# Attention value products: four heads of 32 columns side by side, softmax denominators summed apart

## The diff under test

The value products take 32 stationary columns, the values of one head alone. The four heads of a group are taken side by side, key tile by key tile, each into its own 32 partitions of one PSUM bank, `ps_num`. The score tiles are put in the same order. The columns of ones are gone from `v_st`. For the denominators GpSimd adds the four probability tiles of each head, three additions of 128x512 a head into the new buffer `p_sum`, and a product of each sum with 32 columns of ones goes into a second bank, `ps_den`, in step 5 of the next group. The exponential that reuses a buffer of `p_f` now waits for the value product and for the addition that read it. VectorE adds the own value while it reads the numerators from PSUM, for four heads at once, and adds the denominators of four heads at once; the four copies of ScalarE and the addition of GpSimd that did this are gone.

```diff
...
     TILES = HG * C
-    PAIR = 2 * C
-    BURST = 4
-    FLIGHT = 2 * BURST
+    FLIGHT = 2 * HG
+    SUMS = HG * (C - 1)
     KM = 3 * DH + 1
...
         before.close()
-        v_st = sb1("v_st", [P, C, H, 2 * DH])
+        v_st = sb1("v_st", [P, C, S])
+        p_sum = sb1("p_sum", [P, HG, S])
         v2 = sb1("v2", [P, 4, S])
...
-        def head_of(i):
-
-            return 2 * (i // PAIR) + i % 2
-
-        def keys_of(i):
-
-            return (i % PAIR) // 2
+        def sums_of(G, t, j):
+
+            return SUMS * G + HG * (t - 1) + j + 1
...
         ps_out = ps_score + ps_max
+        ps_num, ps_den = ps_av
...
                     wait(sp, k_lo_made, G + 1)
-                wait(sp, score_mm, TILES * (G - 2) + PAIR * (j // 2 + 1) - 1 + j % 2)
+                wait(sp, score_mm, TILES * (G - 2) + HG * (C - 1) + j + 1)
                 if c < 2:
...
-            def add_own(b, c):
-
-                G, r = C * b + c, c % 2
-                pool.wait_ge(num_made, HG * (G + 1))
-                pool.wait_ge(ov_made, G + 1)
-                pool.tensor_tensor(num[:, r], num[:, r], v2[:, c], ALU.add).then_inc(joined, 1)
+            def add_probabilities(b, g, t, j):
+
+                G = C * b + g
+                pool.wait_ge(p_made, TILES * G + HG * t + j + 1)
+                now = p_f[:, (HG * t + j) % FLIGHT]
+                if t == 1:
+                    wait(pool, den_mm, HG * (G - 1) + j + 1)
+                    pool.tensor_tensor(p_sum[:, j], p_f[:, j], now, ALU.add).then_inc(sum_made, 1)
+                else:
+                    pool.wait_ge(sum_made, sums_of(G, t - 1, j))
+                    pool.tensor_tensor(p_sum[:, j], p_sum[:, j], now, ALU.add).then_inc(sum_made, 1)
...
                                 in_low(b + 1, j)
-                        if i == 6:
+                        if i == 3:
                             own_value(b, g)
-                        if i == 7 and not (first and g == 0):
-                            add_own(*after(b, g, -1))
+                        if i >= HG:
+                            add_probabilities(b, g, i // HG, i % HG)
             batches(pool, batch)
-            add_own(B - 1, C - 1)
...
                 wait(act, av_mm, C * TILES * b)
-                act.copy(v_st[:, t, :, 0:DH],
-                         ps_proj[1 - t % 2][:, :].rearrange("p (h d) -> p h d", d=DH)).then_inc(v_made, 1)
+                act.copy(v_st[:, t], ps_proj[1 - t % 2][:, :]).then_inc(v_made, 1)
...
                 wait(act, av_mm, T - FLIGHT + 1)
+                t, j = i // HG, i % HG
+                if t < 2:
+                    wait(act, sum_made, sums_of(C * b + g - 1, t + 2, j))
+                else:
+                    act.wait_ge(sum_made, sums_of(C * b + g, 1, j))
                 act.activation(p_f[:, i % FLIGHT], ps_score[i % 2][:, :], ACT.Exp, scale=SCALE).then_inc(p_made, 1)
-
-            def attended(b, g, j):
-
-                act.wait_ge(av_mm, TILES * (C * b + g) + PAIR * (j // 2 + 1))
-                if j == 0:
-                    wait(act, attn_stored[g % 2], DMA * (2 * b + g // 2))
-                act.copy(num[DH * j:DH * (j + 1), g % 2],
-                         ps_av[j // 2][2 * DH * (j % 2):2 * DH * (j % 2) + DH, :]).then_inc(num_made, 1)
...
                             v_out(b, i - 2)
-                        if i in (3, 4) and not (first and g == 0):
-                            attended(*after(b, g, -1), i - 1)
                         if not last:
...
                             maxima(*nxt)
-                        if i in (12, 13):
-                            attended(b, g, i - 12)
                         if last:
...
-            def head(b, g, j):
+            def numerator(b, g):
                 G = C * b + g
-                rows = slice(DH * j, DH * (j + 1))
                 dve.wait_ge(ov_made, G + 1)
-                dve.wait_ge(num_made, HG * G + j + 1)
-                dve.tensor_tensor(den[rows, g % 2], ps_av[j // 2][2 * DH * (j % 2) + DH:2 * DH * (j % 2 + 1), :],
-                                  den[rows, g % 2], ALU.add).then_inc(den_made, 1)
+                dve.wait_ge(av_mm, TILES * (G + 1))
+                wait(dve, attn_stored[g % 2], DMA * (2 * b + g // 2))
+                dve.tensor_tensor(num[:, g % 2], ps_num[:, :], v2[:, g], ALU.add).then_inc(num_made, 1)
+
+            def denominator(b, g):
+
+                G = C * b + g
+                dve.wait_ge(ov_made, G + 1)
+                dve.wait_ge(den_mm, HG * (G + 1))
+                dve.tensor_tensor(den[:, g % 2], ps_den[:, :], den[:, g % 2], ALU.add).then_inc(den_made, 1)
...
                 G, r = C * b + g, g % 2
-                dve.wait_ge(den_made, HG * (G + 1))
+                dve.wait_ge(den_made, G + 1)
                 at = slice(S // 4 * n, S // 4 * (n + 1))
...
                 dve.wait_ge(rden_made, 4 * (G + 1))
-                dve.wait_ge(joined, G + 1)
+                dve.wait_ge(num_made, G + 1)
                 dve.tensor_tensor(num[:, r], num[:, r], den[:, r], ALU.mult).then_inc(attn_made, 1)
...
                             qk_low(*nxt)
-                        if i in (4, 5) and started:
-                            head(*after(b, g, -1), i - 2)
+                        if i == 3 and started:
+                            numerator(*after(b, g, -1))
+                        if i == 7 and started:
+                            denominator(*after(b, g, -1))
                         if not last:
...
                             qk(*nxt2)
-                        if i in (13, 14):
-                            head(b, g, i - 13)
                         if i == 14 and started:
...
-                T, r, j, t = TILES * (C * b + g) + i, g % 2, head_of(i), keys_of(i)
+                T, r, j, t = TILES * (C * b + g) + i, g % 2, i % HG, i // HG
                 if i == 0:
...
-            def value_tile(b, g, i):
-
-                G, j, t = C * b + g, head_of(i), keys_of(i)
-                if g == 0 and j == 0:
+            def value_burst(b, g, t):
+
+                G = C * b + g
+                if g == 0:
                     pe.wait_ge(v_made, C * b + t + 1)
                 if t == 0:
-                    wait(pe, den_made, HG * (G - 1) + j + 1)
-                pe.wait_ge(p_made, TILES * G + i + 1)
-                at = 2 * DH * (j % 2)
-                pe.matmul(ps_av[j // 2][at:at + 2 * DH, :], v_st[:, t, HG * g + j, :], p_f[:, i % FLIGHT],
-                          start=(t == 0), stop=(t == C - 1)).then_inc(av_mm, 1)
-
-            def value_burst(b, g, q):
-
-                for i in range(BURST * q, BURST * (q + 1)):
-                    value_tile(b, g, i)
+                    wait(pe, num_made, G)
+                for j in range(HG):
+                    i, at = HG * t + j, slice(DH * j, DH * (j + 1))
+                    pe.wait_ge(p_made, TILES * G + i + 1)
+                    pe.matmul(ps_num[at, :], v_st[:, t, P * g + DH * j:P * g + DH * (j + 1)], p_f[:, i % FLIGHT],
+                              start=(t == 0), stop=(t == C - 1)).then_inc(av_mm, 1)
+
+            def denominators(b, g):
+
+                G = C * b + g
+                wait(pe, den_made, G)
+                for j in range(HG):
+                    pe.wait_ge(sum_made, sums_of(G, C - 1, j))
+                    pe.matmul(ps_den[DH * j:DH * (j + 1), :], ones[:, :], p_sum[:, j],
+                              start=True, stop=True).then_inc(den_mm, 1)
...
                         if i == 1 and not (first and g == 0):
-                            value_burst(*after(b, g, -1), TILES // BURST - 1)
-                        if i > 1 and i % BURST == 1:
-                            value_burst(b, g, i // BURST - 1)
+                            value_burst(*after(b, g, -1), C - 1)
+                        if i > 1 and i % HG == 1:
+                            value_burst(b, g, i // HG - 1)
+                        if i == HG + 1 and not (first and g == 0):
+                            denominators(*after(b, g, -1))
                         if g == 0 and not first and 1 <= i < 1 + C:
...
             batches(pe, batch)
-            value_burst(B - 1, C - 1, TILES // BURST - 1)
+            value_burst(B - 1, C - 1, C - 1)
+            denominators(B - 1, C - 1)
...
```

More of the change, by code:

```diff
@@ L120, in cond_resid_program @@
         spread = sb1("spread", [KE, P], F32R)
+        ones = sb1("ones", [P, DH])
         bias = sb1("bias", [P, 3, C])
@@ L174, in cond_resid_program @@
         zeros_made = sem("zeros_made")
-        v_ones_made = sem("v_ones_made")
+        den_ones_made = sem("den_ones_made")
         ones_made = [sem(f"ones_made{r}") for r in range(2)]
@@ L197, in cond_resid_program @@
         ov_made = sem("ov_made")
+        sum_made, den_mm = sem("sum_made"), sem("den_mm")
         den_made, num_made = sem("den_made"), sem("num_made")
-        joined, rden_made = sem("joined"), sem("rden_made")
+        rden_made = sem("rden_made")
         attn_made = sem("attn_made")
```

(17 more changed lines are left out.)

## The computation

```python
q = (query @ Wq + bq)                     # 16 heads of DH = 32
k, v = key @ Wk + bk, value @ Wv + bv     # for seq1 (x) and seq2
score_prev = einsum('bhqd,bhkd->bhqk', q, k[:, :, :l1]) * SCALE    # masked by length
score_self = (q * k[:, :, l1:]).sum(-1, keepdims=True) * SCALE
weights = softmax(concatenate([score_prev, score_self], -1), axis=-1)
attn = einsum('bhqk,bhkd->bhqd', weights[..., :-1], v[:, :, :l1])
attn = attn + weights[..., -1:] * v[:, :, l1:]
x = x + (attn @ Wo + bo)
h = gelu(x @ W1 + b1)
x = x + concatenate([h @ W2 + b2, h @ We[index] + be[index]], axis=-1)
```

## The kernel as it stood

| | |
|---|---|
| median of 3 executions | 1981.19 us (1977.24 to 1981.42) |
| the profiled execution | 1981.18 us, span 1979.3 us |
| TensorE, products (PE) | busy 1909.4 us, 96% of the span |
| TensorE, weight loads (PEld) | busy 1329.4 us, 67% |
| VectorE (DVE) | 976.5 us, 49% |
| ScalarE (ACT) | 825.8 us, 42% |
| GpSimd (POOL) | 178.6 us, 9% |
| mean granted TensorE clock | 0.984 of full speed |
| value products | 1024 records, 255.5 us busy, mean 620 ns of one |

### One profiled run, no edit

How to read it: one execution, slowest core, us unless ns; L and a number is a source line. 1 busy time by engine, 2 the same in 40 slices (tenths; PEclk the granted TensorE clock), 3 DMA queues, 4 the chain that set the end, 5 groups by cost and what they waited for, 6 DMA issues and landing times.

```text
span 1979.3 us, 25912 instructions
## 1 busy us (share of the span) xinstructions
PE 1909.4 (96%) x8032; PEld 1329.4 (67%) x8032; DVE 976.5 (49%) x1437; ACT 825.8 (42%) x1418; POOL 178.6 (9%) x140
## 2 busy tenths in 40 slices
PE   6999999999999999999999799999999999999997
PEld 5655655656556556556565368888888888888886
DVE  4576585675775775866756663323232323232311
ACT  3354455454454544554544544232323232323222
POOL 3021030030120210300200100000000000000000
PEclk8999999999999999999999879999999999999999
DMA  6151243332331512432321432221212121212111
GB/s 139 33 113 43 68 84 77 60 80 53 76 79 38 117 38 65 90 76 59 75 59 43 142 100 80 35 52 31 54 29 56 27 58 25 60 23 62 21 27 22
DMA packets 337243, 122.15 MB, mean 62 GB/s; under 512 B 285642, under 2 KB 304074, under 8 KB 337170
## 3 DMA queue, kind: packets, MB, share of 16 engines
q1 hardware_dynamic: 336658, 120.83, 28.4%
q10 hardware_dynamic: 512, 0.53, 0.2%
HBM read 53.63 MB, written 16.79 MB: 36 GB/s over the span
## 4 chain that ended last, share of the span: by engine, by line
PE 88%; DVE 5%; issue 3%; SPq 2%; ACT 1%; DMA 1%; POOL 0%; DVEq 0%; ACTq 0%
PE ps_proj L1109 17%; PE ps_av L1185 11%; PE ps_max L1139 6%; PE ps_av L1061 6%; PE ps_av L1063 6%; PE ps_av L1062 6%; PE ps_score L1173 6%; PE ps_proj L1061 3%; PE ps_max L1063 3%; PE ps_score L1063 3%; PE ps_max L1062 3%; PE ps_score L1062 3%; PE ps_score L1061 3%; PE ps_max L1061 3%; PE ps_proj L1062 3%; PE ps_proj L1063 3%
## 5 line engine op out<-in xcount | busy, mean ns | idle before, releaser
L618 ACT ACTIVATE p_f<-ps_score 128x512 f32<-128x512 f32 x512 | 305.2, 598 | 457.4 <-PE ps_score L1173 439.5
L838 DVE TENSOR_REDUCE m_col<-ps_max 128x1 f32<-128x512 f32 x512 | 332.3, 685 | 258.3 <-PE ps_max L1139 257.0
L994 DVE TENSOR_TENSOR h_lo<-h_f,h_hi 128x512 fp32r<-128x512 f32 x128 | 88.3, 690 | 481.2 <-ACT h_hi L729 481.1
L1185 PE MATMUL ps_av<-p_f,v_st 128*64 128x512 f32 x1024 | 255.5, 620 | 0.0
L1173 PE MATMUL ps_score<-stacks 99*128 99x512 f32 x512 | 216.6, 425 | 10.2 <-ACT p_f L618 10.2
L1109 PE MATMUL ps_proj<-in_hi,w_hi 128*128 128x512 f32 x512 | 208.4, 407 | 10.7 <-POOL in_lo L510 7.4
L1139 PE MATMUL ps_max<-stacks 97*128 97x512 f32 x512 | 185.9, 421 | 26.5 <-DVE m_col L838 19.2
L1109 PE MATMUL ps_proj<-in_lo,w_hi 128*128 128x512 f32 x512 | 207.6, 406 | 0.0
L1109 PE MATMUL ps_proj<-in_hi,w_lo 128*128 128x512 f32 x512 | 207.2, 405 | 0.0
L1061 PE MATMUL ps_av<-y_hi,w_hi 128*128 128x512 f32 x512 | 199.4, 390 | 1.5 <-DVE y_lo L990 1.5
L1063 PE MATMUL ps_av<-y_hi,w_lo 128*128 128x512 f32 x512 | 199.2, 389 | 0.0
(11 more groups left out here) (126 smaller groups left out, 2803.0 us busy)
## 6 DMA issues: line engine op xcount, KB each, us to landing
stacks<-parts SPq DMA_DIRECT2D x384, 128.0 KB
raw<-in_x_dram SPq DMA_DIRECT2D x128, 64.0 KB, 2.2
raw<-in_fside_BxSxS_dram SPq DMA_DIRECT2D x128, 64.0 KB, 2.2
attn_scratch<-num SPq DMA_DIRECT2D x32, 256.0 KB, 2.4
x_raw<-in_x_dram SPq DMA_DIRECT2D x128, 64.0 KB, 2.1
a_raw<-attn_scratch SPq DMA_DIRECT2D x32, 256.0 KB, 3.4
we_raw<-in_L_cond_We_dram SPq DMA_DIRECT2D x32, 256.0 KB, 2.8
out_dram<-z_t SPq DMA_DIRECT2D x128, 64.0 KB, 1.9
```

The lines of the kernel that those rows point to most:

```text
L618: act.activation(p_f[:, i % FLIGHT], ps_score[i % 2][:, :], ACT.Exp, scale=SCALE).then_inc(p_made, 1)
L838: dve.tensor_reduce(m_col[:, n % C, n // C:n // C + 1], ps_max[n % 2][:, :], AX.X, ALU.max).then_inc(max_made, 1)
L994: dve.tensor_tensor(h_lo[:, m % 2], h_f[:, :], f(h_hi[:, m % 2]), ALU.subtract).then_inc(h_lo_made, 1)
L1185: pe.matmul(ps_av[j // 2][at:at + 2 * DH, :], v_st[:, t, HG * g + j, :], p_f[:, i % FLIGHT], start=(t == 0), stop=(t == C - 1)).then_inc(a ...
```

## A guess before measuring

TensorE was taken to bound the attention stage, busy 32.44 of 34 us. From 1981 us: minus 104 (bursts), plus 34 (denominators), 13 (maxima waits) and 5 (additions' waits) gives 1929 us, range 1900 to 1965.

## Timing with the edit

Run time went down by 2.8%.

The kernel after the change took 1922.78 us (median of 4 executions, 1920.77 to 1924.15), beside 1980.49 us for the kernel before: a ratio of 0.9716, with a 95% interval of 0.9704 to 0.9727. That is 57.7 us less, where 52 us were forecast.

What follows compares the result with a forecast made beforehand.

Steps and rivals of the forecast that it cites:

- The burst: Attention stage, TensorE: four value products side by side take 1.05 us, 0.8 us off each of 128 bursts, 104 us.
- the rival: TensorE's value products: four narrow ones overlap no more than two, bursts stay 1.86 us, about 2040 us; slower: chance 0.14.
- The denominators' products: TensorE in the attention stage: the denominators add 32 bursts, costing 34 us.
- Waiting for the maxima: Steps 0 to 3, TensorE waiting for m_col: half of the step 1 burst's gain counted as lost, 13 us.
- GpSimd's additions: 12 additions a group, 15.5 us of some 34 us, fit beside in_lo; 5 us taken off for possible waits.
- The 1.4 us a group: VectorE in the attention stage: loses about 1.4 us of work a group.
- All sequences taken alike: Attention stage: 0.8 us saved on each of 128 bursts, 104 us, with no separate term for the last sequence.
- Net: Whole kernel: 1981 us falls to 1929 us, chance 0.83 for faster.

## Review

### Why the prediction was right in its result, and which step missed

The cause of the outcome is the number of value products that TensorE runs at once. Four 32-column products of four heads, each into its own 32 partitions, take 0.99 us as a burst, where four 64-column products took 1.86 us. With heads 2 and 3 sent to the partitions of heads 0 and 1, and nothing else of the change undone, the burst took 1.85 us and the kernel 2019.1 us instead of 1922.8 us. So the side-by-side placing is worth 96.3 us here, and without it the change is slower than the 1980.5 us of before.

The Trainium skill's page "TensorEngine Tiling (Array Packing)", section Tiling Modes, lists four tiles of 128 rows by 32 columns, which can load and multiply in parallel. By that rule a burst is half as long as with two tiles, and the trace agrees with 0.99 against 1.86 us.

- **The burst.** The prediction put it at 1.05 us, from the start-to-start time of short products with 128 moving columns (about 0.12 us a record). It measured 0.99 us; the rival, that narrow products would overlap no more than two do, did not come true.
- **The denominators' products.** It counted 34 us. Their bursts are 0.97 us, 31 us in all, but with these products left out the kernel took 1900.5 us, only 22.3 us less. A part is that the value burst ahead of them is 0.11 us shorter with them behind it, a part that without them TensorE waits longer for VectorE's row maxima (30.9 against 28.5 us); the rest is open.
- **Waiting for the maxima.** It counted 13 us as lost there, because a shorter burst would only make TensorE wait for VectorE's row maxima. That wait grew by 9.3 us, from 19.2 to 28.5 us in all, but hardly for this reason: without GpSimd's additions, and with the bursts just as short, it was 19.9 us.
- **GpSimd's additions: the step that missed.** GpSimd sums the probability tiles, 12 additions a group. The prediction said that they fit beside GpSimd's other work, and took 5 us off for them. The busy time did fit (78.37 of 127.5 us in a loop sequence). But without the additions and the waits on them the kernel took 1899.5 us, 23.3 us less. It asked only whether GpSimd had the time and whether others would wait for the sums, and not what GpSimd's work does to VectorE's: VectorE's operations with two operands in SBUF went from 692 to 1384 ns (num times den) and from 674 to 1402 ns (wo_lo, the low part of a weight), while those with an operand in PSUM stayed at 0.68 us. The 1.4 us a group, 45 us in all, that VectorE was to save shrank to 11.1 us of its busy time (976.5 to 965.4 us).
- **All sequences taken alike.** The prediction spread the gain over 128 bursts. The first seven sequences gave it (62.4 us), and the last one became 6.9 us longer. In its last two groups no projections are left for TensorE, it waits for the others, and VectorE and ScalarE also convert the next stage's weights. With the additions left out of this one sequence the kernel took 1911.7 us, 11.0 us less. With one conversion moved behind the last exponential it took 1917.4 us, 5.4 us less, which shows one link: slow VectorE, late reload of a buffer, ScalarE waiting 5.71 us in its own order ahead of an exponential that TensorE needs. With as many operations of GpSimd in this sequence, but no exponential waiting for one, it took 1917.1 us; since those operations also disturbed VectorE less, the share of contention and of waits in that sequence is not settled.
- **Net.** The total came out at 1922.8 us where 1929 us were forecast, closer than its terms, and in that there is luck. The bursts' gain less the wait for the maxima was forecast at 91 us and measured at 96.3 us; the denominators' products cost 22.3 us and not 34; the additions cost 23.3 us and not 5. These three, each measured by one change to the kernel after, leave 7.0 us of the 57.7 us that no run here assigns; ScalarE's four copies a group, which are gone, may have a part in it.

The Trainium skill's page "SBUF — State Buffer", section Who interferes with whom, says that a VectorE instruction with two SBUF inputs contends with a GpSimd instruction that reads SBUF, and that one with at most one SBUF input, outside the 2-port perf modes, does not. The rows agree: 1384 against 692 ns for two SBUF operands, 679 ns with one in PSUM.

### What to carry to other kernels

When several heads or batches share a product whose output has 32 rows, place four of them in four different groups of 32 output partitions and issue them one behind the other; the placement, not the narrow operand, makes the gain (96.3 us here), and it pays for one more small burst for the denominators (22.3 us). Before work is given to an idle GpSimd, list the VectorE operations that will run beside it and have both operands in SBUF, and count them at up to double. Look at the last pass of a loop by itself: what is bound by TensorE in the body is often bound by something else there.

### What was not expected of the hardware

Two products can begin before those ahead of them are done. In the kernel whose value products used two positions, two denominator products started at 504.92 us, ahead of the last records of the value burst at 505.34 us. Presumably they are the two whose positions the values left free, but the trace does not name positions. It gained little: the pair of bursts took 2.70 us instead of 2.82 us.

The granted clock took part in the end of the attention stage. Behind it come 64 one-column products with 128-column stationary operands. The stretches of these products and of the time ahead of them, of the kernel before and then of the kernel after (columns as in the stages above):

```profile
1154.00:1163.20 9.20, 9.20 (x66) 9.20 (x66) 2.78 (x4) 2.60 (x4) 1.27 (x1) 0.77 0.64 174
...
1100.00:1151.60 51.60, 40.35 (x107) 13.18 (x106) 36.16 (x52) 31.82 (x60) 3.82 (x3) 0.74 0.37 118
```

```profile
1034.00:1093.20 59.20, 39.26 (x135) 11.57 (x135) 44.10 (x49) 28.48 (x53) 35.84 (x25) 0.67 0.35 105
1093.20:1106.90 13.70, 13.70 (x66) 13.70 (x65) 1.57 (x3) 0.83 (x1) 0.00 (x0) 0.50 0.37 97
```

They took 9.2 us at a granted clock of 0.77 before, and 13.7 us at 0.50, the lower level of 1.2 GHz, after the change, where TensorE had been busy for 39.26 of the 59.2 us ahead of them (40.35 of 51.6 us before the change). These 4.5 us are a part of the 6.9 us by which the last sequence became longer. How much of them the additions cause is open: without additions in the last sequence the 64 products took 9.2 us at 0.77, but without any additions 11.8 us at 0.59, each in one profiled execution.
